# Metaformer layer on eight cores: expert weights folded by TensorE matmuls, w_out loaded late, four more tiles of products on ScalarE and GpSimd

## Chip, cores and metric

The kernel runs on all 8 cores of one Trainium2 chip. Each core computes 4 of the 32 images and no core talks to another. The metric is the device time in microseconds (us) of the slowest core. Before the change it is 431.79 us, the median of three runs (431.15 to 432.83).

A core has five engines with an instruction queue each: TensorE (PE in the profile; PEld is its weight load), VectorE (DVE), ScalarE (ACT), GpSimd (POOL) and SyncE (SP), which here only issues DMAs. They are tied together by semaphores.

## The reference, cut to what matters

```python
def layer(x):                                   # x: 32 x 64 x 64 x 128, float32
    h = layernorm(x, 1e-6)                      # over the 128 channels
    q, k, v = split(h @ w_qkv, 3)               # 4 heads of 32
    q = softmax(q, over the 32) / sqrt(32)      # per token and head
    k = softmax(k, over the 4096 tokens of an image)
    context = k^T @ (v / 4096)                  # per image and head, 32 x 32
    o = (q @ context) @ w_out + b_out
    x = x + layernorm(o, 1e-5) * ln_scale
    t = layernorm(x, 1e-5)                      # mixture of experts, top 2 of 8
    p, i = top_k(softmax(t @ router_w + router_b), 2); p = p / sum(p)
    y = sum over the two chosen e: p_e * (t @ expert_w[e] + expert_b[e])
    return x + y
```

All eight experts are computed for every token, and a gate of eight numbers per token, zero but for the chosen two, weighs them.

## The kernel before

A core's 16,384 tokens are 32 groups of 512 (index m), and a group is four tiles of 128 tokens (index t). Eight groups make an image. The work is a software pipeline written out by hand: the program runs through slots n = 0, 1, 2, ..., and in slot n each step is done for group m = n - LAG[step]. The table ORDER gives, for each phase of the program and each engine, the order in which that engine takes the steps of a slot. The phases are boot (slots 0 to 2), fill (3 to 7), r8 to r14 (one slot each, while more and more steps come in), main (15 to 33), drain (34 to 41) and tail (42 on). A step that is wanted waits on semaphores of the steps before it, so an engine whose next step isn't ready stands still with all that is queued behind it.

For this case the steps are these. `st1` (DVE) takes mean and variance of a group; `rlog`, `rexp`, `nmean` (ACT) make 1/sigma (tile rs) and the negated mean of all layernorms of a slot; `xn1` (POOL, L699) normalises; `x1t` (PE) transposes to PSUM; `hi1` (ACT, L512) and `lo1` (DVE) split the result in two float16 parts; `kt`, `ket`, `ctx` are the key projection, the transposed exponentials and the context sum. From slot 8 on q follows, from slot 11 the attention output `o` with its layernorm (`st3`, `x2`, `st2`, `xn2`), then the router (`rout`, `top`, ... `gate`), and 15 slots behind the input the experts.

**Experts.** `experts.t.h` are three float16 matmuls of 512 columns into one of three PSUM banks (px): half 0 holds experts 0 to 3 of tile t, half 1 experts 4 to 7. Half 1 of every tile is weighed by ACT (`prod`, four instructions at L605) into the tile prod, and POOL adds these up (`pairs` L751, `ysum` L759) and to the output (`y` L775). Half 0 is weighed and summed by DVE (`weigh`, four instructions at L1012). Of the last tile (t = 3), half 0 goes to ACT too (`prod3`, L616) for groups m < 20; POOL then sums 5 instead of 4 tiles (1280 and 640 columns instead of 1024 and 512) and does one more instruction (`sum3`, L766). From m = 20 on (ALL_ON_DVE = 20) DVE weighs it. The last group, m = 31, is summed by DVE itself (`finish`, L1023 to L1030), which waits for POOL's `y` of group 30.

**Weights (`prepare`).** x is multiplied by weights split in float16 parts, scaled so that the largest is 1024. For w_qkv this happens in slot 0: DVE takes the row maxima of wq, PE turns them (L344), DVE takes their maximum (row_max, L796), PE spreads it to all partitions (L346), DVE makes the scale, ACT and DVE make the two parts. Between the turn and L796 DVE's queue holds the row means of w_out and b_out (L793, L794), which wait for their loads and for that of ln_scale (all issued by ACT at the start, b_out and ln_scale broadcast to 128 partitions). For the experts the last channel of t is replaced by a constant that carries the bias (the channels sum to zero), so the weight's last row is subtracted from all rows, and the bias is put in its place: POOL subtracts in quarters (L676) in slots 2, 3, 3 and 4, from a second copy of expert_w's last row broadcast by a 512 KB DMA (we_last, L318), with a broadcast of the router's last row (wr_last, L320). L676 waits for all four of these loads (w_in). Then a DMA writes the biases (slot 5), DVE takes the maxima (slot 6), POOL scales (slot 9, L682), ACT rounds (slot 10), POOL takes the low part (slot 11, L688).

SP loads tiles 0 to 3 of x, then the expert weights, then the other tiles, each of which waits for an earlier `xn1`.

## Time and profile before

| | |
|---|---|
| time, median of 3 runs | 431.79 us |
| profiled execution, its own time | 431.64 us |
| its span (slowest core, core 3), the others | 429.9 us (427.7 to 429.9) |
| outside the span | 1.7 us |
| busy share PE, DVE, ACT, POOL | 91%, 93%, 78%, 83% |
| mean granted TensorE clock, core 3 | 0.975 |
| first expert matmul of group 0 | 88.3 us from the start |
| of group 20, of group 31 | 317.2 us, 416.6 us |

The span is the time from the first to the last instruction of the slowest core. The busy share of PE says little, as its matmuls overlap. Expert matmuls of successive groups start 11.4 us apart in the middle of the program, 10.2 us apart for groups 21 to 25, and then ever closer, down to 6.7 us for the last two.

### The profile page before, as it was taken

The page shows a single profiled execution, that of the slowest core. Times are in us where ns is not written, and L with a number is a line of the kernel's source. Part 1 is how long each engine was busy: PE and PEld are TensorE (multiplying, and loading weights), DVE is VectorE, ACT ScalarE, POOL GpSimd, SP SyncE. Part 2 cuts the span into 40 slices and gives each one's busy share as a digit, 9 for nine tenths or more (in the row PEclk, how much of TensorE's full clock was granted, in tenths as well). Part 3 has the DMA queues.
Part 4 walks back from the last instruction along what each step waited for, and adds up shares of the span by engine and source line. Part 5 has one row for each costly group of instructions (what it writes and reads, how often), then busy time and mean ns, then how long its engine had stood idle before and what let it go on. Part 6 is the DMA issues. An engine that isn't in the chain of part 4 may idle for free. (4 is left out here: it accounts for less than half of the span.)

```text
span 429.9 us, 10930 instructions; the slowest of 8 cores (427.7 to 429.9 us)
## 1 busy us (share of the span) xinstructions
PE 390.2 (91%) x2698; PEld 254.5 (59%) x2698; DVE 397.8 (93%) x1530; ACT 333.4 (78%) x1045; POOL 358.3 (83%) x568
## 2 busy tenths in 40 slices
PE   3479788789999999999999999999999999999883
PEld 3247666666666666666667666666665555544321
DVE  1669889999999999999999999999999999999987
ACT  1267756669998899999988999998887776777773
POOL 3188755549999899999998999998889888888973
PEclk9599899999999999999999999999999999999998
DMA  5723211000211112111111111000000000010011
GB/s 113 146 72 79 71 26 51 25 2 2 50 50 52 49 52 51 50 50 52 36 44 44 28 52 51 26 26 27 25 27 27 26 27 27 25 49 27 27 49 49
DMA packets 12369, 18.92 MB, mean 44 GB/s; under 512 B 1427, under 2 KB 4243, under 8 KB 12308
## 3 DMA queue, kind: packets, MB, share of 16 engines
q1 hardware_dynamic: 11728, 17.84, 14.5%
q10 hardware_dynamic: 580, 0.40, 0.6%
q8 instruction: 23, 0.38, 0.4%
q14 instruction: 38, 0.31, 0.3%
HBM read 9.84 MB, written 8.39 MB: 42 GB/s over the span
## 5 line engine op out<-in xcount | busy, mean ns | idle before, releaser
L605 ACT ACTIVATE prod<-px,gate 128x128 f32<-128x128 f32 x512 | 149.8, 399 | 14.0 <-PE px L481 12.7
L1012 DVE SCALAR_TENSOR_TENSOR acc<-px,gate,acc 128x128 f32<-128x128 f32 x324 | 110.5, 341 | 1.4
L479 PE MATMUL px<-we_h,x2h 128*128 128x512 f16 x256 | 96.9, 378 | 5.6 <-DVE acc L1012 4.5
L481 PE MATMUL px<-we_h,x2l 128*128 128x512 f16 x256 | 97.0, 379 | 0.0
L480 PE MATMUL px<-we_l,x2h 128*128 128x512 f16 x256 | 96.9, 379 | 0.0
L751 POOL TENSOR_TENSOR prod<-prod 128x1280 f32<-128x1280 f32 (+1 forms) x31 | 84.0, 2710 | 4.8 <-ACT prod L605 4.7
L699 POOL TENSOR_SCALAR xn<-xa,nmean,rs 128x128 f32<-128x128 f32 x128 | 55.6, 449 | 18.9 <-ACT rs L565 16.8
L716 POOL TENSOR_SCALAR xn<-x,nmean,rs 128x128 f32<-128x128 f32 x128 | 55.4, 448 | 1.0 <-ACT rs L565 1.0
L441 PE MATMUL pq<-mix,qt 128*128 128x256 f32 x224 | 54.6, 387 | 0.3
L479 PEld LDWEIGHTS px<-we_h,x2h 128*128 128x128 f16 x256 | 24.8, 97 | 39.8 <-issue 30.8
L359 PE MATMUL t<-ident,xn 128*128 128x128 f32 x256 | 40.0, 280 | 9.1 <-POOL xn L699 8.6
L441 PEld LDWEIGHTS pq<-mix,qt 128*128 128x128 f32 x224 | 40.6, 190 | 8.7 <-issue 3.0
L759 POOL TENSOR_TENSOR prod<-prod 128x640 f32<-128x640 f32 (+1 forms) x31 | 45.0, 1451 | 0.7
L481 PEld LDWEIGHTS px<-we_h,x2l 128*128 128x128 f16 x256 | 24.9, 97 | 30.3
L775 POOL TENSOR_TENSOR acc<-acc,prod 128x512 f32<-128x512 f32 x31 | 39.3, 1267 | 3.1 <-DVE acc L1012 0.6
L1012 DVE SCALAR_TENSOR_TENSOR acc<-px,gate,x 128x128 f32<-128x128 f32 x108 | 37.2, 344 | 3.3 <-PE px L481 2.5
L706 POOL TENSOR_TENSOR qn<-qe,qr 128x512 f32<-128x512 f32 x32 | 33.5, 1047 | 7.4 <-DVE qr L918 7.4
L359 PEld LDWEIGHTS t<-ident,xn 128*128 128x128 f32 x256 | 29.8, 144 | 16.3 <-POOL xn L699 10.5
L404 PE MATMUL t<-xn,ke 128*128 128x129 f32 x256 | 36.9, 287 | 1.7 <-ACT ke L533 1.1
L404 PEld LDWEIGHTS t<-xn,ke 128*128 128x128 f32 x256 | 32.1, 195 | 4.0 <-ACT ke L533 3.8
L886 DVE SCALAR_TENSOR_TENSOR x<-pq,rs,xa 128x128 f32<-128x128 f32 x112 | 33.8, 339 | 0.0
L480 PEld LDWEIGHTS px<-we_l,x2h 128*128 128x128 f16 x256 | 24.9, 97 | 10.3
(151 smaller groups left out, 938.9 us busy)
## 6 DMA issues: line engine op xcount, KB each, us to landing
xa<-in_x SPq DMA_DIRECT2D x32, 256.0 KB, 3.5
out<-acc SPq DMA_DIRECT2D x31, 256.0 KB, 2.3
prod<-in_L_ffn_expert_w SPq DMA_DIRECT2D x2, 512.0 KB, 9.7
out<-acc SPq DMA_DIRECT2D x2, 128.0 KB, 1.7
wq<-in_L_conv_w_qkv ACTq DMA_DIRECT2D x1, 192.0 KB, 3.4
wo<-in_L_conv_w_out ACTq DMA_DIRECT2D x1, 64.0 KB, 3.1
bo<-in_L_conv_b_out ACTq DMA_DIRECT2D x1, 64.0 KB, 6.4
ln_s<-in_L_conv_ln_scale ACTq DMA_DIRECT2D x1, 64.0 KB, 9.2
```

The source lines that it names most:

```text
L359: last = nc.tensor.transpose(dst[:, tile_of(t)], src(t), ident[:, :])
L404: last = mm(ctx_ps(m), ke[:, m % 2, tile_of(t)], xn1[:, m % XN, t, :], start=(t == 0), stop=(t == T - 1))
L441: last = mm(attention_banks(m)[:, t * 2 * P:(t + 1) * 2 * P], qt[:, m % 2, tile_of(t)], mix[:, b % 2, :], start=True, stop=True)
L479: mm(bank, hi, we_h[:, w], start=True, stop=False)
L480: mm(bank, hi, we_l[:, w], start=False, stop=False)
L481: mm(bank, lo, we_h[:, w], start=False, stop=True).then_inc(S["exps" if half else "expv"], 1)
L605: last = af(prod[:, m % 2, e, tile_of(t)], unit_bank(m, 2 * t + 1)[:, e * P:(e + 1) * P], ACT.Copy, scale=gate[:, m % 2, t, HALF + e:HALF ...
L699: last = gp.tensor_scalar(xn1[:, m % XN, t, 0:P], xa[:, m % XA, tile_of(t)], nmean[:, n % 2, LN1 + t:LN1 + t + 1], rs[:, n % 2, LN1 + t:LN ...
L716: last = gp.tensor_scalar(xn2[:, m % 2, tile_of(t)], x2[:, m % X2, tile_of(t)], nmean[:, n % 2, LN2 + t:LN2 + t + 1], rs[:, n % 2, LN2 + t ...
L751: gp.tensor_tensor(prod[:, r, 0:2, groups], prod[:, r, 0:2, groups], prod[:, r, 2:4, groups], ALU.add).then_inc(S["pairs"], 1)
L759: gp.tensor_tensor(prod[:, r, 0, groups], prod[:, r, 0, groups], prod[:, r, 1, groups], ALU.add).then_inc(S["ysum"], 1)
L1012: v.scalar_tensor_tensor(out=a, in0=unit_bank(m, 2 * t)[:, e * P:(e + 1) * P], scalar=gate[:, m % 2, t, e:e + 1], in1=x2[:, m % X2, tile_o ...
```

## The change

There are two parts, and new rows in ORDER for every phase but main.

1. Preparing the weights. The subtraction of the last row is a matmul with a 128 x 128 matrix `fold` (identity with -1 in the last row and 0 in the last column), and the bias comes in by a second matmul of one row; PE does this in quarters in slots 3 to 6 and leaves the result in PSUM. we_last and wr_last, POOL's subtraction and scaling, and ACT's bias DMAs are gone. ACT makes the rounded weights and the scaled ones (for the low part) straight from PSUM, in slot 9. w_out, b_out and ln_scale are loaded by SP behind the expert weights, their means are taken by DVE in slot 5, and POOL centres and scales them in slots 6 and 8. DVE's slot 0 no longer waits for them.
2. The tiles of weighing. Instead of groups 20 to 31, DVE weighs half 0 of the last tile only for groups 20, 21, 22, 23, 25, 27, 29 and 31. In groups 24, 26, 28 and 30 ACT and POOL do.

```diff
-PREPARE = dict(rows=(5, 6, 7, 8), wo=1, fold=(2, 3, 3, 4), cast=5, largest=6, top=7, scale=8, raw=9, high=10, mix=9, low=11, use=12)
-ALL_ON_DVE = 20
+PREPARE = dict(rows=(1, 2, 3, 7), mean=5, centre=6, wo=8, fold=(3, 4, 5, 6), largest=7, top=8, scale=9, high=9, mix=9, free=10, low=(10, 11, 11, 12), use=12)
+FOUR_ON_DVE = (20, 21, 22, 23, 25, 27, 29, 31)
 ORDER = {
     "boot": dict(
-        act=("nmean rlog rexp hi1 prepare"),
+        act=("hi1 rlog nmean rexp prepare"),
...
     "tail": dict(
-        pool=("xn2 pairs gb ysum gc gap y prepare gate sum3"),
+        pool=("xn2 prepare pairs gb ysum gc gap sum3 gate y"),
...
@@ sync
             sp.dma_start(wr[:, :], router_w).then_inc(S["w_in"], 16)
-            sp.dma_start(we_last.rearrange("c (e n) -> c e n", e=E),
-                         expert_w[:, P - 1, :].partition_broadcast(P)).then_inc(S["w_in"], 16)
-            sp.dma_start(wr_last[:, :], router_w[P - 1, :].partition_broadcast(P)).then_inc(S["w_in"], 16)
+            sp.dma_start(be[:, :], expert_b.rearrange("e n -> (e n)").unsqueeze(0)).then_inc(S["w_in"], 16)
+            sp.dma_start(br[:, :], router_b.unsqueeze(0)).then_inc(S["w_in"], 16)
+            sp.dma_start(wo[:, 0:P], w_out).then_inc(S["wo_in"], 16)
+            sp.dma_start(bo[:, 0:P], b_out.partition_broadcast(P)).then_inc(S["wo_in"], 16)
+            sp.dma_start(ln_s[:, :], ln_scale.partition_broadcast(P)).then_inc(S["wo_in"], 16)
@@ tensor
             def prepare(n):
+                for k, at in enumerate(PREPARE["fold"]):
+                    if n == at:
+                        if k == 0:
+                            pe.wait_ge(S["foldm"], 2)
+                            pe.wait_ge(S["zeroed"], 3)
+                            pe.wait_ge(S["w_in"], 16 * 4)
+                            mm(folded_wr, fold[:, :], wr[:, :], start=True, stop=False)
+                            mm(folded_wr, last_row[:, :], br[:, :], start=False, stop=True)
+                        quarter = slice(k * 2 * P, (k + 1) * 2 * P)
+                        mm(folded_we[:, quarter], fold[:, :], we[:, quarter], start=True, stop=False)
+                        mm(folded_we[:, quarter], last_row[:, :], be[:, quarter], start=False, stop=True).then_inc(S["folded"], 1)
@@ scalar
             def products_last(m):
-                if m < ALL_ON_DVE:
+                if m not in FOUR_ON_DVE:
...
                 if n == PREPARE["high"]:
-                    act.wait_ge(S["escaled"], 3)
-                    act.wait_ge(S["eraw"], 2)
-                    nc.scalar.copy(we_h[:, :], we).then_inc(S["ehigh"], 1)
-                    nc.scalar.copy(wr_h[:, :], wr[:, :]).then_inc(S["ehigh"], 1)
+                    act.wait_ge(S["escaled"], 2)
+                    af(we_h[:, :], folded_we, ACT.Copy, scale=wscale[:, 1:2])
+                    af(wr_h[:, :], folded_wr, ACT.Copy, scale=wscale[:, 2:3])
+                    af(we, folded_we, ACT.Copy, scale=wscale[:, 1:2])
+                    af(wr[:, :], folded_wr, ACT.Copy, scale=wscale[:, 2:3]).then_inc(S["ehigh"], 1)
@@ gpsimd
             def prepare(n):
-                for q, at in zip(quarters, PREPARE["fold"]):
-                    if n == at:
-                        pool.wait_ge(S["w_in"], 16 * 4)
-                        gp.tensor_tensor(we[:, q], we[:, q], we_last[:, q], ALU.subtract).then_inc(S["folded"], 1)
...
+                if n == PREPARE["centre"]:
+                    pool.wait_ge(S["centred"], 1)
+                    gp.tensor_scalar(mean_w[:, :], mean_w[:, :], 1.0 / P, None, ALU.mult).then_inc(S["centred"], 1)
+                    pool.wait_ge(S["centred"], 2)
+                    gp.tensor_scalar(wo[:, 0:P], wo[:, 0:P], mean_w[:, 0:1], None, ALU.subtract).then_inc(S["centred"], 1)
...
@@ vector
-            def split_wq_centre_wo():
+            def split_wq():
                 dve.wait_ge(S["wq_in"], 16)
                 v.tensor_reduce(wmax[:, 0:1], wq[:, :], op=ALU.max, axis=AX_X, apply_absolute_value=True).then_inc(S["qmaxed"], 1)
-                dve.wait_ge(S["wo_in"], 16 * 3)
-                v.tensor_reduce(mean_w[:, 0:1], wo[:, 0:P], op=ALU.add, axis=AX_X)
-                v.tensor_reduce(mean_w[:, 1:2], bo[:, 0:P], op=ALU.add, axis=AX_X).then_inc(S["centred"], 1)
                 dve.wait_ge(S["qturned"], 1)
                 v.tensor_reduce(row_max[0:1, 0:1], px[0:1, 2 * P:3 * P], op=ALU.max, axis=AX_X).then_inc(S["qtop"], 1)
...
             def weigh(m, t, e):
-                if t == T - 1 and m < ALL_ON_DVE:
+                if t == T - 1 and m not in FOUR_ON_DVE:
                     return
```

GpSimd's queue at the start, from the two masks to its fifth normalised group before (the names are out<-in, `xn` is the normalised x, `prod` holds the expert weights here):

```order
L659 AFFINE_SELECT head_mask<-ones 128x128
L662 AFFINE_SELECT head_mask<-head_mask 128x128
L699 TENSOR_SCALAR xn<-xa,nmean,rs 128x128 x8
L676 TENSOR_TENSOR prod<-prod 128x256
L699 TENSOR_SCALAR xn<-xa,nmean,rs 128x128 x4
L676 TENSOR_TENSOR prod<-prod 128x256 x2
L699 TENSOR_SCALAR xn<-xa,nmean,rs 128x128 x4
L676 TENSOR_TENSOR prod<-prod 128x256
L678 TENSOR_TENSOR wr<-wr,wr_last 128x8
L699 TENSOR_SCALAR xn<-xa,nmean,rs 128x128 x4
```

The same stretch in the changed kernel:

```order
L676 AFFINE_SELECT head_mask<-ones 128x128
L679 AFFINE_SELECT head_mask<-head_mask 128x128
L686 MEMSET x2h 128x512
L687 MEMSET x2l 128x512
L717 TENSOR_SCALAR xn<-xa,nmean,rs 128x128 x4
L686 MEMSET x2h 128x512
L687 MEMSET x2l 128x512
L717 TENSOR_SCALAR xn<-xa,nmean,rs 128x128 x8
L686 MEMSET x2h 128x512
L687 MEMSET x2l 128x512
L717 TENSOR_SCALAR xn<-xa,nmean,rs 128x128 x12
L690 TENSOR_SCALAR mean_w<-mean_w 128x2
```

The subtractions that stood between the second and the fifth group's normalisation are gone, and three pairs of memsets stand there in their place.

TensorE's queue in slots 1 to 3 before (`t<-ident,xn` is x1t, `px<-ident,ket` is ket, the rows that write pk or pq are kt):

```order
L359 MATMUL t<-ident,xn 128x128 x8
L390 MATMUL pk<-x1h,wq_h 128x512
L391 MATMUL pk<-x1h,wq_l 128x512
L392 MATMUL pk<-x1l,wq_h 128x512
L390 MATMUL pq<-x1h,wq_h 128x512
L391 MATMUL pq<-x1h,wq_l 128x512
L392 MATMUL pq<-x1l,wq_h 128x512
L359 MATMUL px<-ident,ket 128x128 x4
L359 MATMUL t<-ident,xn 128x128 x4
L404 MATMUL t<-xn,ke 128x129 x4
```

The same in the changed kernel, up to the transpose of slot 3:

```order
L397 MATMUL pk<-x1l,wq_h 128x512
L364 MATMUL t<-ident,xn 128x128 x4
L495 MATMUL pq<-wr,fold 128x8
L496 MATMUL pq<-br,last_row 128x8
L498 MATMUL px<-prod,fold 128x256
L499 MATMUL px<-be,last_row 128x256
L364 MATMUL px<-ident,ket 128x128 x4
L395 MATMUL pq<-x1h,wq_h 128x512
L396 MATMUL pq<-x1h,wq_l 128x512
L397 MATMUL pq<-x1l,wq_h 128x512
L364 MATMUL t<-ident,xn 128x128 x4
```

The first fold stands ahead of slot 3's ket, kt and x1t; it is the instruction that now waits for the expert weights.

GpSimd's last two slots before (sums of groups 29 and 30):

```order
L751 TENSOR_TENSOR prod<-prod 128x2x512
L728 TENSOR_TENSOR oh<-oh,e 128x4x8
L759 TENSOR_TENSOR prod<-prod 128x512
L733 TENSOR_TENSOR oh<-oh 128x4x8
L775 TENSOR_TENSOR acc<-acc,prod 128x512
L741 TENSOR_TENSOR gate<-oh,r 128x32
L751 TENSOR_TENSOR prod<-prod 128x2x512
L759 TENSOR_TENSOR prod<-prod 128x512
L775 TENSOR_TENSOR acc<-acc,prod 128x512
```

The same in the changed kernel:

```order
L769 TENSOR_TENSOR prod<-prod 128x2x512
L746 TENSOR_TENSOR oh<-oh,e 128x4x8
L777 TENSOR_TENSOR prod<-prod 128x512
L751 TENSOR_TENSOR oh<-oh 128x4x8
L759 TENSOR_TENSOR gate<-oh,r 128x32
L793 TENSOR_TENSOR acc<-acc,prod 128x512
L769 TENSOR_TENSOR prod<-prod 128x1280
L777 TENSOR_TENSOR prod<-prod 128x640
L784 TENSOR_TENSOR acc<-prod,x 128x128
L793 TENSOR_TENSOR acc<-acc,prod 128x512
```

The gate of the last group moves ahead of the sum of group 29, and the sums of group 30 are one tile wider, with one instruction more.

## Rows read from the trace of the kernel before

**Rows 1.** Timeline of core 3: start us, length us, engine, line, what; idle and releaser.
```profile
5.47 0.42 PE L344 MATMUL px<-ident,wmax 128*1 128x128 f32 x1
...
11.80 0.27 DVE L796 TENSOR_REDUCE row_max<-px 1x1 f32<-1x128 f32 x1
...
18.85 0.30 ACT L565 ACTIVATE rs<-lnv,ln_xs 128x4 f32<-128x4 f32 x1
...
22.35 0.73 POOL L676 TENSOR_TENSOR prod<-prod 128x256 f32<-128x256 f32 x1 [4.61 <-DMA wr_last<-in_L_ffn_router_w]
...
23.06 1.73 POOL L699 TENSOR_SCALAR xn<-xa,nmean,rs 128x128 f32<-128x128 f32 x4
...
26.43 1.73 POOL L699 TENSOR_SCALAR xn<-xa,nmean,rs 128x128 f32<-128x128 f32 x4 [0.26 <-ACT rs L565]
```

**Rows 2.** Timeline of core 7, the same places.
```profile
8.03 0.27 DVE L796 TENSOR_REDUCE row_max<-px 1x1 f32<-1x128 f32 x1
...
15.06 0.30 ACT L565 ACTIVATE rs<-lnv,ln_xs 128x4 f32<-128x4 f32 x1
...
20.36 1.73 POOL L699 TENSOR_SCALAR xn<-xa,nmean,rs 128x128 f32<-128x128 f32 x4
```

**Rows 3.** Core 3: SP's issue of router_w, its time to landing.
```profile
8.39 0.80 SPq L317 DMA_DIRECT2D wr<-in_L_ffn_router_w  x1
...
wr<-in_L_ffn_router_w SPq DMA_DIRECT2D x1, 4.0 KB, 7.8
```

**Rows 4.** Core 3, line L309: x's tile 1, issued at 4.2 us.
```profile
DMA to landing us min/median/max: 8.2/8.2/8.2
```

**Rows 5.** Windows, core 3: busy us of PE, PEld, DVE, ACT, POOL; clock, DMA share.
```profile
10.00:20.00 10.00, 3.83 (x13) 2.37 (x13) 5.20 (x20) 2.85 (x9) 1.94 (x4) 0.50 0.76 149
...
50.00:60.00 10.00, 8.86 (x63) 6.45 (x60) 7.17 (x18) 6.25 (x13) 6.40 (x11) 0.83 0.23 54
```

**Rows 6.** A transpose of four tiles in the timeline; the page's group of float32 matmuls.
```profile
17.80 1.11 PE L359 MATMUL t<-ident,xn 128*128 128x128 f32 x4 [4.05 <-POOL xn L699]
...
L441 PE MATMUL pq<-mix,qt 128*128 128x256 f32 x224 | 54.6, 387 | 0.3
```

**Rows 7.** Windows of the drain and the tail, core 3, columns as in rows 5.
```profile
348.00:358.00 10.00, 9.31 (x64) 5.29 (x63) 9.95 (x42) 7.18 (x24) 8.25 (x13) 1.00 0.08 28
...
402.60:410.00 7.40, 6.55 (x42) 2.93 (x41) 6.82 (x34) 5.75 (x20) 7.40 (x12) 1.00 0.10 38
410.00:416.60 6.60, 5.78 (x25) 1.82 (x23) 5.75 (x19) 5.26 (x18) 5.77 (x8) 1.00 0.11 40
```

**Rows 8.** Groups of the page: busy us, mean ns | idle before.
```profile
L605 ACT ACTIVATE prod<-px,gate 128x128 f32<-128x128 f32 x512 | 149.8, 399 | 14.0 <-PE px L481 12.7
L1012 DVE SCALAR_TENSOR_TENSOR acc<-px,gate,acc 128x128 f32<-128x128 f32 x324 | 110.5, 341 | 1.4
```

**Rows 9.** POOL's groups by shape.
```profile
L751 POOL TENSOR_TENSOR prod<-prod 128x1280 f32<-128x1280 f32 x20 | 58.1, 2903 | 2.7 <-ACT prod L605 2.6
...
L759 POOL TENSOR_TENSOR prod<-prod 128x640 f32<-128x640 f32 x20 | 31.0, 1550 | 0.2
L751 POOL TENSOR_TENSOR prod<-prod 128x1024 f32<-128x1024 f32 x11 | 25.9, 2358 | 2.2 <-ACT prod L605 2.2
L759 POOL TENSOR_TENSOR prod<-prod 128x512 f32<-128x512 f32 x11 | 14.0, 1271 | 0.6
L766 POOL TENSOR_TENSOR acc<-prod,x 128x128 f32<-128x128 f32 x20 | 9.2, 462 | 0.0
```

**Rows 10.** Timeline of core 3, the end.
```profile
418.12 2.35 POOL L751 TENSOR_TENSOR prod<-prod 128x1024 f32<-128x1024 f32 x1 [1.33 <-ACT prod L605]
...
421.98 1.27 POOL L775 TENSOR_TENSOR acc<-acc,prod 128x512 f32<-128x512 f32 x1 [0.17 <-DVE acc L1012]
...
422.22 1.58 DVE L1023 TENSOR_TENSOR prod<-prod 128x512 f32<-128x512 f32 x1
...
426.06 0.68 DVE L1023 TENSOR_TENSOR prod<-prod 128x512 f32<-128x512 f32 x1
```

215 lines of the change are left out of this document (106 added, 109 removed).

## The prediction

> **What bounds the kernel now.** I read the cores first (spans 427.7 to 429.9 us: no core stands out), then the windows, then the timeline of the start and of the end. The windows show three regimes. From about 90 to 310 us DVE and PE are busy all the time and a group takes 11.4 us; ORDER's row for main is untouched, so I take that stretch as it is. At the end DVE is busy 9.95 of 10 us while GpSimd is at 8.25 and ScalarE at 7.18 [rows 7]. At the start nobody is busy: 5.20 us of DVE and 1.94 us of GpSimd in the ten us from 10 to 20 [rows 5].
>
> The start is a chain of waits. PE has turned the row maxima of w_qkv at 5.89 us, but DVE reads them only at 11.80, behind the loads of w_out, b_out and ln_scale [rows 1]. That looks like the bottleneck, and it isn't the last one. On core 7 the same instruction runs at 8.03, 3.8 us earlier, and the rs of group 2 follows it by the same 7.0 us (15.06; on core 3 18.85), yet group 2 is normalised at 20.36, only 2.7 us before core 3's 23.06 [rows 1, 2]. What ends last is GpSimd's first subtraction: it stands in the queue ahead of group 2's normalisation and waits for wr_last, the last of four weight loads, until 22.35 [rows 1]. From there a group takes 3.37 us (23.06 to 26.43), and GpSimd waits for rs: the loop is xn1, transpose, hi1, rs.
>
> **The start, step by step.** Both waits go. DVE's maximum comes at 5.9 instead of 11.80. Tile 1 of x then has to be there: it landed at 4.2 + 8.2 = 12.4 [rows 4], while ln_scale's broadcast was on the same engines. With the broadcasts behind it I expect about 9.5, and keep 12.4 as the other end. Group 1 is normalised one statistics-and-rs step behind, at about 10.6 (14 at the late end). The new boot order puts hi1 ahead of rs, so group 2 follows by xn1 1.73, transpose 1.11, hi1 0.6, rs 0.3 and some 0.6 of gaps, 4.3 in all: 15 us (18), against 23.06.
>
> What is late next is the load itself, now on PE. The first fold stands ahead of slot 3's ket, kt and x1t and waits for router_w and the two short bias loads. router_w landed at 8.39 + 7.8 = 16.2 [rows 3], with more in front of it than it will have; I use 14 to 16.2. A float32 matmul of 256 columns costs 54.6 / 112 = 0.49 us at the full clock (two of the 224 rows each) [rows 6], so the first fold is 2 x 0.49 and two tiny ones, 1.1 us, and 2.1 at half clock. The granted clock from 10 to 20 us was 0.50, the 1.2 GHz level, after a stretch in which PE did nothing [rows 5]. Then come ket, kt and x1t. A transpose of four tiles took 1.11 us at that level [rows 6]; counting the three jobs as such a transpose each gives 3.3 us, or 1.7 at the full clock. hi1, rs and the gaps are 1.4. That puts group 3's normalisation between 14 + 1.1 + 1.7 + 1.4 = 18.2 and 16.2 + 2.1 + 3.3 + 1.4 = 23.0; I take 21.2, nearer the late end because the clock was low, 5.2 us earlier than 26.43.
>
> Three folds of 0.98 us follow in slots 4 to 6. The loop is not bound by PE, which has most of a us spare in it; I charge 0.25 each, 0.7 in all (nothing to 3 us). For the ramp (slots 8 to 14): GpSimd loses four subtractions (0.73 each), the scaling and one row of small ones and gains seven short instructions, neither near its limit; ScalarE gets one more pass over 1024 columns in slot 9, about 1 us, beside idle time; DVE loses some 1.6 us of w_out work in slots 0 and 1, part of which sat in the chain already counted. DVE has 2.83 us idle between 50 and 60 [rows 5], which the new orders may use or widen. I take a gain of 0.5 (from a loss of 2.5 to a gain of 3). **Sum of the start: 5.2 - 0.7 + 0.5 = 5.0 us earlier at the first expert matmul, with ends at 0 and 9.** The late w_out must be there in slot 5 and mixed in slot 11; at 30 us and 50 us it has ample time, so I price it at nothing. Its broadcasts stand ahead of tile 4 on SP's queue, which the half-megabyte broadcast that goes stood ahead of before, so tile 4 should not be later.
>
> As to the clock, the Trainium skill ("TensorE: Matmul & The Clock Gate", HAM oscillation) says that an idle PE is put back to its low clock and must earn the high one again. The trace agrees (0.50 from 10 to 20 us). It speaks against putting float32 matmuls into a thin stretch, and it is one of the rivals below.
>
> **The end, step by step.** Each of groups 24, 26, 28 and 30 takes four instructions of 0.341 us from DVE, about 1.45 us with their spacing, gives ScalarE four of 0.399 [rows 8], and gives GpSimd 2.903 - 2.358 + 1.550 - 1.271 + 0.462 = 1.29 us [rows 9].
> - Group 24, where a group takes 10.2 us and DVE 9.95 of 10: GpSimd 8.25 + 1.29 and ScalarE 7.18 + 1.6 fit, PE's 9.31 comes near. Gain 1.1.
> - Group 26, at 9 us per group: GpSimd is already near 9 of 10. Gain 0.4.
> - Group 28: GpSimd sums it between 402.6 and 410, where it is busy 7.40 of 7.40 and DVE 6.82 [rows 7]. The 1.29 us lengthens GpSimd's slot; the gate moved ahead of y in the new tail takes about the same back from the chain. Gain 0 (loss 1.3).
> - Group 30: DVE has four instructions less before group 31. But ScalarE's 5.26 of 6.60 grows to 6.9 [rows 7], and GpSimd's sums of group 30, which start at 418.12 on ScalarE's last product and end at 423.25 [rows 10], grow to 6.4 us. `finish` waits for them. Gain 0.5 (loss 1.5 to gain 1.4).
>
> **Sum of the end: 2.0 us, with ends at a gain of 4 and a loss of 2.**
>
> GpSimd and DVE also meet. At 422.22 DVE's L1023 took 1.58 us beside GpSimd's L775, and 0.68 alone at 426.06 [rows 10]. The Trainium skill ("SBUF — State Buffer", Who interferes with whom) has it that a DVE instruction with two SBUF inputs contends with a GpSimd instruction that reads SBUF, and that one with at most one such input does not. The trace agrees: the weighing instructions, one of whose inputs is PSUM, keep their 0.34 us beside a busy GpSimd. By this rule, moving work from them to GpSimd costs DVE nothing but in `finish`, where a wider sum of group 30 can hold it longer. That is in the loss of 1.5 above.
>
> **Sum.** 431.64 (the profiled execution: 429.9 of span and 1.7 around it) - 5.0 - 2.0 = **424.6 us**. The profiled execution lies 0.15 us under the median of 431.79, which changes nothing.
>
> **Rivals.**
> - *The start gives more, and the ramp too.* If router_w lands at 14, PE's clock stays at the full level, and the new orders close DVE's idle time in the ramp, the start gives 8.5 and the end 3: 431.64 - 11.5 = 420.1. For it: on core 7 rs of group 2 is there at 15.06 with two waits still in the way. Against it: on core 3 the clock was low for those ten us. Chance 0.20.
> - *GpSimd bounds the end.* Groups 28 and 30 cost their 1.29 us each on an engine that is busy 7.40 of 7.40, and the gains at 24 and 26 are 0.5 together, so the end loses 2: 431.64 - 5.0 + 2.0 = 428.6. For it: [rows 7]. Against it: the gate goes ahead of y, and ScalarE, not GpSimd, starts the last sum. Chance 0.14.
> - *The start is given back.* The head start is lost when the chain through context, mix and attention output binds in slots 8 to 12, as tuned orders fit one timing only, and only 1.5 us of it and nothing at the end stay: 430.1. For it: DVE's 2.83 idle us there are waits on such a chain. Against it: that chain starts from work which itself starts earlier. Chance 0.09.
> - *Slower: PE at 1.2 GHz bounds the fill.* At that level a slot of the fill costs PE ket, kt, x1t and the context sum, four jobs counted as 1.11 each, and a fold of 1.95: 6.4 us against a loop of 3.37. From more than two such slots on the gain of 7 is gone; with four of them the time is 431.64 - 7.0 + 4 x 3.0 = 436.6. For it: the clock of 0.50 [rows 5]. Against it: PE so busy did not keep the low clock later in this trace. Chance 0.04.
>
> The forecast has the remaining 0.53. Half a per cent, 2.2 us, is about what a measurement of this kernel can tell from no change. The forecast, the first two rivals and a little of the third lie beyond it: faster 0.88, same 0.08 (most of the third), slower 0.04. The forecast's own range is 422 to 427; for 8 in 10 I add most of the first two rivals: 419.8 to 429.0.
>
> **What would show it.** In the profile after: the maximum of w_qkv's rows near 6 us with no wait for ln_scale ahead of it; group 2 normalised near 15 us and group 3 near 21; PE's first fold waiting for a weight load, ending before 18; the first expert matmul at 83 instead of 88.3; 229 us from there to group 20 as before; and from the expert matmuls of group 20 to the end 110.7 instead of 112.7. A first expert matmul later than 87 would make the start wrong, an unchanged stretch behind group 20 the end. A granted clock of 0.5 for more than 7 us after 20 us would speak for the last rival.

## The result, and the profile after

The changed kernel takes 429.46 us (median of 5 runs, 428.74 to 429.88) against 431.79 us (431.15 to 432.83, 5 runs) for the kernel before: a ratio of 0.994, 95% interval 0.992 to 0.996. The gain is 2.3 us; the prediction said 7.2 and 424.6 us, with a range up to 429.0. The direction was right. The size, and the range, were not. The kernels' times are medians of executions in which no die's cores ran longer at a lower granted clock; some executions did (3 of 8 of z1 below, at 479 to 488 us).

The times of the slowest core in both profiled executions, us from the start:

| | before (core 3) | after (core 7) | difference | predicted |
|---|---|---|---|---|
| maximum of w_qkv's rows | 11.8 | 6.5 | -5.3 | -5.9 |
| group 2 normalised | 23.1 | 14.7 | -8.4 | -8 |
| group 3 normalised | 26.4 | 20.6 | -5.8 | -5.2 |
| group 7 normalised | 40.1 | 35.8 | -4.3 | -4.5 |
| group 0's first expert matmul | 88.3 | 84.5 | -3.8 | -5.0 |
| from there to group 20's | 229.0 | 229.3 | +0.3 | 0 |
| from there to the end | 112.7 | 113.9 | +1.3 | -2.0 |

So the start gave most of what was said, and the end cost time instead of giving some. On all eight cores the last stretch takes 112.6 to 112.7 us before and 113.8 to 114.1 after, so it is no matter of one core.

The page of the kernel after, its busy shares and its chain of waits by engine:

```profile
PE 394.1 (92%) x2718; PEld 259.5 (61%) x2718; DVE 393.6 (92%) x1510; ACT 338.4 (79%) x1063; POOL 359.1 (84%) x571
...
PE 69%; DVE 17%; issue 7%; ACT 4%; POOL 1%; DMA 1%; DVEq 0%; ACTq 0%
```

DVE has lost 16 weighings and stands at 92% of a shorter span all the same. The timeline of core 7 at the start, the lines that answer to [rows 1]:

```profile
6.05 0.37 PE L349 MATMUL px<-ident,wmax 128*1 128x128 f32 x1 [0.37 <-DVE wmax L811]
6.46 0.28 DVE L813 TENSOR_REDUCE row_max<-px 1x1 f32<-1x128 f32 x1 [0.46 <-PE px L349]
...
13.23 0.44 PE L495 MATMUL pq<-wr,fold 128*128 128x8 f32 x2
...
14.12 1.22 PE L498 MATMUL px<-prod,fold 128*128 128x256 f32 x2
14.69 1.73 POOL L717 TENSOR_SCALAR xn<-xa,nmean,rs 128x128 f32<-128x128 f32 x4 [2.42 <-ACT rs L580]
15.27 1.22 PE L499 MATMUL px<-be,last_row 1*128 1x256 f32 x2
16.42 1.11 PE L364 MATMUL px<-ident,ket 128*128 128x128 f32 x4
...
18.61 1.06 PE L364 MATMUL t<-ident,xn 128*128 128x128 f32 x4
...
20.59 1.73 POOL L717 TENSOR_SCALAR xn<-xa,nmean,rs 128x128 f32<-128x128 f32 x4 [3.24 <-ACT rs L580]
21.16 0.60 PE L498 MATMUL px<-prod,fold 128*128 128x256 f32 x2
```

Both old waits are gone: DVE reads the turned maxima 0.4 us after PE starts on them, and GpSimd waits for rs alone. From 13.23 on PE works without a gap until the transposes of group 2 at 18.61, and every instruction takes about twice what it takes later (L498 1.22 against 0.60, the transposes 1.06 to 1.11 against 0.60 to 0.66): PE is at its 1.2 GHz level. On core 6, where the same instructions take as long, the granted clock reads 0.50 from 10 to 18 us.

The windows of core 7, for [rows 5] and [rows 7] (busy us of PE, PEld, DVE, ACT, POOL; clock, DMA share, GB/s); the last three are the ten us before group 24's expert matmuls, then about those from group 29's to group 30's and from there to group 31's:

```profile
10.00:20.00 10.00, 9.12 (x29) 5.80 (x30) 4.47 (x10) 3.58 (x13) 4.39 (x10) 1.00 0.86 121
50.00:60.00 10.00, 7.81 (x56) 5.99 (x55) 8.25 (x22) 5.10 (x16) 5.67 (x9) 1.00 0.08 26
344.40:354.40 10.00, 8.85 (x64) 5.48 (x63) 9.89 (x43) 7.44 (x24) 8.08 (x13) 1.00 0.07 26
399.80:407.20 7.40, 6.79 (x43) 2.97 (x42) 6.44 (x36) 6.34 (x23) 7.16 (x9) 1.00 0.10 37
407.20:413.90 6.70, 5.98 (x25) 1.97 (x24) 5.21 (x18) 5.27 (x20) 6.62 (x11) 1.00 0.10 39
```

Before group 31, DVE went from 5.75 to 5.21 and GpSimd from 5.77 to 6.62 of about 6.7 us. The distance from group 30's first expert matmul to group 31's hardly changed (6.75 and 6.67 us on the median core): what group 30 costs comes behind it.

### The profile page after: what moved, and what is told of

Its sections match the earlier page's. It is cut to its first block, busy times and chain, and to the rows that moved or that the text cites. A ratio compares the mean times of both kernels' runs of the same rounds, so it can differ in the third digit from the quotient of the medians.

```text
span 427.7 us, 10973 instructions; the slowest of 8 cores (426.1 to 427.7 us)
## 1 busy us (share of the span) xinstructions
PE 394.1 (92%) x2718; PEld 259.5 (61%) x2718; DVE 393.6 (92%) x1510; ACT 338.4 (79%) x1063; POOL 359.1 (84%) x571
## 3 DMA queue, kind: packets, MB, share of 16 engines
q1 hardware_dynamic: 10980, 17.51, 13.8%
## 4 chain that ended last, share of the span: by engine, by line
PE 69%; DVE 17%; issue 7%; ACT 4%; POOL 1%; DMA 1%; DVEq 0%; ACTq 0%
PE t L364 11%; PE px L484 10%; PE pq L446 10%; PE px L485 10%; PE px L486 10%; DVE acc L1021 6%; PE t L409 6%; DVE st L867 3%; DVE t L995 1%; PE pk L395 1%; ACT prod L620 1%; PE pq L381 1%; PE pk L397 1%; PE pk L396 1%; PE pq L383 1%
## 5 line engine op out<-in xcount | busy, mean ns | idle before, releaser
L1021 DVE SCALAR_TENSOR_TENSOR acc<-px,gate,acc 128x128 f32<-128x128 f32 x312 | 105.8, 339 | 1.5
L769 POOL TENSOR_TENSOR prod<-prod 128x1280 f32<-128x1280 f32 (+1 forms) x31 | 86.2, 2780 | 3.6 <-ACT prod L620 3.6
L777 POOL TENSOR_TENSOR prod<-prod 128x640 f32<-128x640 f32 (+1 forms) x31 | 45.9, 1482 | 0.1
L793 POOL TENSOR_TENSOR acc<-acc,prod 128x512 f32<-128x512 f32 x31 | 39.5, 1275 | 2.5
L1021 DVE SCALAR_TENSOR_TENSOR acc<-px,gate,x 128x128 f32<-128x128 f32 x104 | 35.7, 344 | 6.2 <-PE px L486 5.3
L364 PEld LDWEIGHTS t<-ident,xn 128*128 128x128 f32 x256 | 30.4, 145 | 13.3 <-POOL xn L717 3.9
```

Source lines behind the costliest of these rows:

```text
L364: last = nc.tensor.transpose(dst[:, tile_of(t)], src(t), ident[:, :])
L769: gp.tensor_tensor(prod[:, r, 0:2, groups], prod[:, r, 0:2, groups], prod[:, r, 2:4, groups], ALU.add).then_inc(S["pairs"], 1)
L777: gp.tensor_tensor(prod[:, r, 0, groups], prod[:, r, 0, groups], prod[:, r, 1, groups], ALU.add).then_inc(S["ysum"], 1)
L1021: v.scalar_tensor_tensor(out=a, in0=unit_bank(m, 2 * t)[:, e * P:(e + 1) * P], scalar=gate[:, m % 2, t, e:e + 1], in1=x2[:, m % X2, tile_o ...
```

## The experiments

In all of them the stretches are read off the same instructions. The columns are medians over the eight cores: group 0's first expert matmul (start), group 20's to group 24's, 24's to 31's, 31's to the end, and the last three together; the ratio is to the kernel before on the same chip. The runs went over several chips, on which the kernel before took 431.4 to 433.0 us, so medians of different rows compare less well than ratios and stretches.

| kernel | start | 20-24 | 24-31 | 31-end | 20-end | median us | ratio (95%) |
|---|---|---|---|---|---|---|---|
| before | 87.8 | 40.7 | 58.6 | 13.3 | 112.6 | 431.79 | 1 |
| after | 84.3 | 40.4 | 59.7 | 13.8 | 113.9 | 429.46 | 0.994 (0.992-0.996) |
| e1 | 83.7 | 40.4 | 60.9 | 12.5 | 113.8 | 429.32 | 0.994 (0.992-0.996) |
| e2 | 83.8 | 41.2 | 58.8 | 13.3 | 113.2 | 428.51 | 0.992 (0.990-0.994) |
| e3 | 84.3 | 41.2 | 62.6 | 15.2 | 119.1 | 434.28 | 1.006 (1.004-1.008) |
| b1 | 88.5 | 40.7 | 58.9 | 13.3 | 112.9 | 433.32 | 1.004 (1.002-1.006) |
| v1 | 84.7 | 40.4 | 59.7 | 12.5 | 112.6 | 428.66 | 0.990 (0.988-0.992) |
| d1 | 84.5 | 40.7 | 57.8 | 12.9 | 111.4 | 427.12 | 0.986 (0.984-0.989) |
| s1 | 83.1 | 41.2 | 58.8 | 13.3 | 113.2 | 428.12 | 0.989 (0.987-0.991) |
| s2 | 87.6 | 41.2 | 58.8 | 13.2 | 113.2 | 432.14 | 0.998 (0.997-1.000) |
| v2 | 82.1 | 40.4 | 59.6 | 12.5 | 112.5 | 427.97 | 0.992 (0.990-0.993) |
| f1 | 81.6 | 40.4 | 59.6 | 12.5 | 112.5 | 427.03 | 0.990 (0.988-0.992) |
| m1 | 84.2 | 40.4 | 59.6 | 13.2 | 113.3 | 428.89 | 0.994 (0.993-0.996) |
| m2 | 84.3 | 40.4 | 60.2 | 12.5 | 113.1 | 428.63 | 0.993 (0.992-0.995) |
| p1 | 84.3 | 40.9 | 59.7 | 12.5 | 113.1 | 428.71 | 0.994 (0.991-0.996) |
| p2 | 84.5 | 63.7 | 72.0 | 12.5 | 148.2 | 474.51 | 1.100 (1.098-1.103) |
| p3 | 84.3 | 52.4 | 66.3 | 12.5 | 131.2 | 453.76 | 1.052 (1.049-1.054) |
| p4 | 82.4 | 40.4 | 59.6 | 12.5 | 112.6 | 428.48 | 0.993 (0.990-0.996) |

The stretches of the end repeat within 0.2 us from core to core (but for e3, p2 and p3), while the start spreads over 1.2 to 3.3 us, in v2 over 5.1; so the end is read from the stretches and not from the medians.

### The end: lists or tiles (e1, e2, e3)

Three kernels take the changed kernel's two end parts apart: e1 has the new order lists with no tile moved, e2 the old lists (drain and tail) with none moved, e3 the old lists with the four tiles moved.

```diff
-FOUR_ON_DVE = (20, 21, 22, 23, 25, 27, 29, 31)
+FOUR_ON_DVE = (20, 21, 22, 23, 24, 25, 26, 27, 28, 29, 30, 31)   # e1, e2
     "drain": dict(...), "tail": dict(...)                        # e2, e3: the kernel before's
-        pool=("xn2 pairs gb ysum gc gap y prepare gate sum3"),   # e3: tail, sum3 ahead of y
+        pool=("xn2 pairs gb ysum gc gap sum3 y prepare gate"),
```

> The changed kernel (429.46 us, 1.2 us slower than before from the expert matmuls of group 20 to the end: 113.9 against 112.7) with DVE weighing half 0 of the last tile in all of groups 20 to 31 again; the new orders of every phase stay. Theory A (the moved tiles cost: GpSimd and ScalarE are the ones waited for at the end): group 20 to the end falls to 112.2 or less, 427.9 in all. Theory B (the moved tiles gain what they were to gain, and the new orders of drain and tail lose it): 2 us slower than the changed kernel, 431.5, with 116 us behind group 20.

> The changed kernel with the whole end of before: orders of drain and tail and all of groups 20 to 31 on DVE. Both theories: the start keeps its 3.8 us and the end is that of before (112.7 us behind group 20), 431.8 - 3.8 = 428.0 us. If it is 429.5, part of the start's gain is lost whatever the end looks like.

> The changed kernel with the orders of drain and tail of before (GpSimd's tail with sum3 ahead of y, as it must be), and with half 0 of the last tile of groups 24, 26, 28 and 30 on ScalarE and GpSimd. Theory A: slower than the kernel with the old end by 1.5 to 3 us (GpSimd gets 1.29 us more in slots where it is busy all the time, and group 30's sums end later): 430. Theory B: faster than it by 2 us, 426.

With no tile moved the new lists take 113.8 us for the end and the old ones 113.2: the new lists alone lose 0.6. They gain 0.8 up to group 24 and 0.8 behind group 31, and lose 2.1 between. In the old lists the moved tiles cost 5.8 us. Neither theory on e1 came out, e2's end is 0.5 longer than both theories had it, and e3 lost about twice what theory A said. A loss of 0.3 us more stands ahead of group 20: its expert matmuls run in slot 35, and the new lists begin at slot 34. From group 0's to group 20's it is 229.0 us in e1 and 228.7 in e2, and nearly all of it is between groups 19 and 20 (11.0 after 10.7).

The waits of e3 from 395 to 411 us say how the moved tiles cost so much in the old lists (engine, line, what it waited for: us in total, times, the longest):

```profile
DVE acc L1021 <- PE px L486: 3.9, 3, 2.3
...
PE px L484 <- ACT prod L631: 2.0, 1, 2.0
```

L631 is ScalarE's weighing of a moved tile. In the old tail's list for ScalarE `prod3` stands last, so the bank stays full, PE waits 2 us for it, and DVE 2.3 us for PE. The tiles can't be moved in the old lists; the new ones have a price of their own, which I had put at nothing.

### Which of the four tiles pays (v1, m1, m2, and the two side by side)

```diff
-FOUR_ON_DVE = (20, 21, 22, 23, 25, 27, 29, 31)
+FOUR_ON_DVE = (20, 21, 22, 23, 25, 27, 29, 30, 31)               # v1: group 30 back on DVE
+FOUR_ON_DVE = (20, 21, 22, 23, 25, 27, 28, 29, 30, 31)           # m2: 28 too
     "tail": dict(...)                                            # m1: as m2, with the old tail's lists, sum3 ahead of y
```

> The changed kernel (429.46) with only the last moved tile taken back: DVE weighs half 0 of the last tile of group 30 as well, ScalarE and GpSimd keep those of 24, 26 and 28. Theory G30: with the new orders the moved tiles brought the expert matmuls of group 31 forward by 1.3 us (413.9 against 415.2), and the tile of group 30 then gave 1.4 back, as its products and its 1.3 us wider sums stand between group 31's last products and the end. Then 1.0 to 1.4 us less, 428.2. Rival: the gain before group 31 comes from group 30's own tile as well (DVE relieved right ahead of it), and nothing changes, 429.3 to 429.5.

> The changed kernel with only groups 24 and 26 moved off VectorE (28 and 30 kept on it), and with the kernel before's order lists for the last slots (42 on; GpSimd's has sum3 ahead of y). Beside its twin with the new lists for these slots. From the sums so far (new lists against old, all tiles on VectorE: 0.3 us gained and lost again within slots 34 to 41, and 1.0 lost up to group 31's experts against 0.7 gained after it), theory A says that the old lists of the last slots are worth 0.3 us at most: 112.7 to 113.1 from group 20's first expert matmul to the end here. Rival B (the old lists need moved tiles kept away from the end, and then lose nothing): 112.0 to 112.4, with group 31's first expert matmul a microsecond sooner than in the twin and no more time after it.

> The changed kernel with only groups 24 and 26 moved off VectorE (28 and 30 kept on it), new order lists everywhere. What is group 28's move worth? With 24, 26 and 28 moved the stretch from group 20's first expert matmul to the end took 112.6 us, with none 113.8. Theory A (each of the three is worth the same, 0.4 us): 113.0. Rival B (28's move costs as 30's does, since its products reach GpSimd among the closing sums): 112.2. Rival C (28's is the one that pays): 113.5.

From e1 (none) to m2 (24 and 26) the end shortens from 113.8 to 113.1, with 28 it is 112.6, and with 30 it is 113.9 again. Groups 24 and 26 gain 0.7 together, 28 gains 0.5, 30 loses 1.3. The distances between groups part the first two: from e1 to m2 the one from 25 to 26 falls by 0.35 us, and those from 27 to 29 by 0.37 together, so each of the two tiles gave about 0.4. m1 stands at 113.3, 0.2 to 0.3 behind m2, so the new tail's lists are worth that much also without the two late tiles; both theories on m1 missed a little, A by less. If the two add, the new lists of slots 34 to 41 lose 0.8 behind group 20's first expert matmul.

The 1.3 us of group 30 can be read off the timelines. First the changed kernel (core 7), then v1 (core 1):

```profile
413.59 1.17 ACT L631 ACTIVATE prod<-px,gate 128x128 f32<-128x128 f32 x4
...
414.60 2.38 ACT L620 ACTIVATE prod<-px,gate 128x128 f32<-128x128 f32 x8
...
414.90 0.38 PE L484 MATMUL px<-we_h,x2h 128*128 128x512 f16 x1 [0.19 <-ACT prod L631]
...
415.87 2.88 POOL L769 TENSOR_TENSOR prod<-prod 128x1280 f32<-128x1280 f32 x1 [1.07 <-ACT prod L620]
...
415.94 0.38 PE L484 MATMUL px<-we_h,x2h 128*128 128x512 f16 x1 [0.23 <-ACT prod L620]
...
418.83 1.54 POOL L777 TENSOR_TENSOR prod<-prod 128x640 f32<-128x640 f32 x1
...
420.45 0.45 POOL L784 TENSOR_TENSOR acc<-prod,x 128x128 f32<-128x128 f32 x1
...
420.73 0.73 DVE L1032 TENSOR_TENSOR prod<-prod 128x512 f32<-128x512 f32 x1
...
421.04 1.54 POOL L793 TENSOR_TENSOR acc<-acc,prod 128x512 f32<-128x512 f32 x1
421.49 1.37 DVE L1035 TENSOR_TENSOR prod<-prod 128x256 f32<-128x256 f32 x1
422.89 0.42 DVE L1039 TENSOR_TENSOR acc<-acc,prod 128x256 f32<-128x256 f32 x1
```

```profile
415.94 2.36 POOL L769 TENSOR_TENSOR prod<-prod 128x1024 f32<-128x1024 f32 x1 [0.59 <-ACT prod L620]
...
418.37 1.27 POOL L777 TENSOR_TENSOR prod<-prod 128x512 f32<-128x512 f32 x1
...
419.81 1.27 POOL L793 TENSOR_TENSOR acc<-acc,prod 128x512 f32<-128x512 f32 x1 [0.17 <-DVE acc L1021]
...
420.86 0.77 DVE L1032 TENSOR_TENSOR prod<-prod 128x512 f32<-128x512 f32 x1
...
421.66 0.43 DVE L1035 TENSOR_TENSOR prod<-prod 128x256 f32<-128x256 f32 x1
422.12 0.42 DVE L1039 TENSOR_TENSOR acc<-acc,prod 128x256 f32<-128x256 f32 x1
```

Group 31's first expert matmul is at 413.90 in the first and 414.4 in the second. Two things follow it. ScalarE does the four moved instructions (1.17 us) ahead of group 31's tiles, then two of these back to back, and PE waits for its banks: the first closing sum L1032 starts 6.8 us behind group 31's first expert matmul instead of 6.4. And GpSimd's last sum ends at 422.58 instead of 421.08. L1035 runs beside it in the changed kernel and takes 1.37 us, in v1 it comes behind it and takes 0.43. L1039, the next one, starts 2.16 us after L1032 instead of 1.26. That makes 0.4 + 0.9 = 1.3.

Two things share the 0.9, and no run parts them. L1039 waits for L793 by semaphore, as `finish` waits for group 30's `y`; and L1035 meets L793 in SBUF, the contention of [rows 10]. An estimate from the lines: with L1035 at its 0.43 us and L793 at the 1.27 it has in v1, L793 would end at 422.31 and L1039 start near 422.35, still 0.4 later after L1032 than in v1. So the wait is worth some 0.4, and contention at most the other 0.5. The Trainium skill ("SBUF — State Buffer", Who interferes with whom) has a DVE instruction with two SBUF inputs contend with a GpSimd instruction that reads SBUF, and the order of issue decide which one is held up; the trace agrees, as L793 began 0.45 us ahead of L1035, which took three times as long.

The kernels with and without group 30's move, side by side on one chip, no edit beyond v1's:

> The changed kernel as it is, on one chip with its twin that keeps group 30's last tile on VectorE. The stretch from group 20's first expert matmul to the end 113.8 to 114.0 us; ratio to the kernel before 0.993 to 0.995.

> The changed kernel with group 30's last tile kept on VectorE, beside the changed kernel as it is. If the profile's account of the end holds, 112.6 us from group 20's first expert matmul to the end and a median 1.0 to 1.5 us lower than its twin's. Rival: the difference was between chips, and here the two lie within 0.5 us.

Medians of 429.62 and 428.45 us, ratios of 0.994 (0.992-0.997) and 0.991 (0.988-0.993) to the kernel before; 113.9 and 112.6 us for the end on the median core. The profile's 1.3 us are there, and the medians differ by 1.2 us, as expected; the rival is out. v1 is the best plain version: the changed kernel less group 30's move.

### How much of DVE's time is on the path (d1)

On e2, three of the four weighings of the last tile are cut to 8 of 128 columns in groups 20 to 31, so those columns of the output lack these experts.

```diff
+                wide = 8 if m >= 20 and t == T - 1 and e else P
-                a = acc[:, m % 4, tile_of(t)]
+                a = acc[:, m % 4, t * P:t * P + wide]
```

> The kernel with the new start and the old end (428.51), with work left out: of half 0 of the last tile of groups 20 to 31 DVE's second to fourth instruction do 8 of 128 columns. That takes some 0.7 us per group off DVE, 8 us in all, puts nothing on any other engine and moves no instruction. If DVE is what bounds groups 20 to 26 (my prediction's step), the expert matmuls go from 10.2 to 9.5 us apart there and the time falls by 6 to 8 us, to 421 or 422. If a chain that goes round through PE, the statistics of the attention output, ScalarE and back bounds them, they stay at 10.0 to 10.2 us and the time falls by 2 us or less, most of it behind group 30.

Its groups of DVE by shape (us busy, mean ns of one | idle before):

```profile
L1022 DVE SCALAR_TENSOR_TENSOR acc<-px,gate,acc 128x128 f32<-128x128 f32 x288 | 98.2, 341 | 1.1
...
L1022 DVE SCALAR_TENSOR_TENSOR acc<-px,gate,acc 128x8 f32<-128x8 f32 x36 | 7.7, 214 | 0.3
```

Thirty-six instructions became 0.127 us shorter, 4.6 us in all, and the end 1.9 us shorter (113.2 to 111.4). Four tenths of DVE's saved time reach the end, though DVE is busy 9.9 of 10 us there. For a DVE bound I had expected 6 to 8 us, having taken the narrow instruction for nearly free; a bound by DVE alone would have given at most the 4.6. The 1.9 is the size that the other theory said (2 us or less), but not its place: groups 21 to 26 are 0.2 us closer each, and only 0.4 comes behind group 31. What takes the rest, the loop through the other engines' queues or something else, isn't shown. The moved tiles of groups 24, 26 and 28 are alike: 12 instructions of 0.34, 4.1 us, gave 1.2. Weighings in a row start 0.26 us apart in the trace, as their records overlap (330.33 and 330.59 us on core 3 of the kernel before), so they took about 3.1 us of DVE's time rather than 4.1, and four tenths of that is again 1.2.

### Where the new lists lose (p1, p2, p3)

All on e1. p1 gives slots 38 to 41 the kernel before's lists again; p2 gives slots 34 to 41 the old list of VectorE alone, p3 that of TensorE alone.

```diff
-    (34, 'drain'), (42, 'tail')
+    (34, 'drain'), (38, 'drain_b'), (42, 'tail')                  # p1; drain_b is the kernel before's drain
     "drain": dict(... dve=(...) ...)                              # p2: dve row of the kernel before; p3: pe row
```

> The changed kernel's lists with all of the last twelve groups on VectorE, and in slots 38 to 41 the kernel before's lists in place of the new ones. With the new lists throughout: 40.4 us from group 20's first expert matmul to group 24's, 60.9 from there to group 31's, 12.5 to the end (113.8 in all); with the old ones from slot 34 on 41.2, 58.8 and 13.2 (113.2). Theory A (the new lists gain in slots 34 to 37 and lose in 38 to 41, each by its own): 40.4, 59.8 and 12.5, 112.7 in all. Rival B (what they gain up to group 24 is borrowed, work put off to a later slot, and must be paid back): the gain goes at group 24 to 28 whatever the lists there, 113.5 to 114 in all.

> The changed kernel's lists with all of the last twelve groups on VectorE, and in slots 34 to 41 the kernel before's list for VectorE alone. Theory A (VectorE is the engine busiest there, so its list makes the difference): near the time of the old lists, 112.9 or less from group 20's first expert matmul to the end. Rival B (the lists of TensorE and ScalarE fit their own VectorE list, and a mix fits neither): 115 or more. Rival C (VectorE's list makes no difference): 113.8 as with all new.

> The changed kernel's lists with all of the last twelve groups on VectorE, and in slots 34 to 41 the kernel before's list for TensorE alone. Theory A (VectorE's list makes the difference): 113.8 from group 20's first expert matmul to the end, as with all new. Rival B (a mix of lists fits neither): 115 or more. Rival C (it is TensorE's list, which in the new one puts attend and the context's work behind the last experts): 113.0 or less.

p1's end takes 113.1, between A's 112.7 and B's 113.5. The old lists of slots 38 to 41 give 0.7 back, and half a us of the gain up to group 24 goes with them (40.9, after 40.4). As group 24's expert matmuls run in slot 39, slots 38 and 39 lie ahead of them, so this doesn't tell a gain that was borrowed from one that the lists of these slots made. p2 and p3 tell of the lists what no sum of instructions can: one engine's list out of step with the others' costs 34 and 17 us behind group 20's first expert matmul, and 45 and 24 us of the kernel's time, both rivals B. Waits between 322 and 362 us, first e1, then p2:

```profile
POOL gap L741 <- DVE top L989: 4.6, 3, 1.6
...
PE px L484 <- DVE acc L1021: 1.2, 4, 0.3
```

```profile
POOL gap L741 <- DVE top L989: 13.0, 2, 6.5
...
PE px L484 <- DVE acc L1021: 10.0, 5, 2.4
```

PE waits for a bank up to 2.4 us at a time instead of 0.3. So no single engine's list can be named as the one that loses; the lists of a phase are one thing.

### The start: which wait was the last one (b1)

The kernel before, with w_out's means, centring and scaling taken from slots 0 and 1 to slot 4:

```diff
-PREPARE = dict(rows=(5, 6, 7, 8), wo=1,
+PREPARE = dict(rows=(5, 6, 7, 8), wo=4,
             def split_wq_centre_wo():
-                dve.wait_ge(S["wo_in"], 16 * 3)
-                (the two reductions to mean_w, centring and scaling: now in scale_wo)
```

> The kernel before, with DVE's means, centring and scaling of w_out and b_out moved from slots 0 and 1 to slot 4, so that DVE's maximum of w_qkv no longer stands behind their loads; nothing else is changed. Theory F (the subtraction on GpSimd that waits for wr_last ends last): the maximum moves from 11.8 to 6 us, group 2's normalisation stays at 23, the time stays at 431.8 (-0.5 to +0.5). Rival W (the wait for w_out's loads was what the change took away): group 2's normalisation near 17, time 3 to 4 us shorter, 428.

```profile
16.04 0.30 ACT L565 ACTIVATE rs<-lnv,ln_xs 128x4 f32<-128x4 f32 x1
...
22.25 0.72 POOL L676 TENSOR_TENSOR prod<-prod 128x256 f32<-128x256 f32 x1 [6.70 <-DMA wr_last<-in_L_ffn_router_w]
22.96 1.74 POOL L699 TENSOR_SCALAR xn<-xa,nmean,rs 128x128 f32<-128x128 f32 x4
```

The rs of group 2 is there at 16.04 instead of 18.85, and the normalisation starts at 22.96, 0.1 earlier than before (on the median core 21.7 after 22.6), as GpSimd now waits 6.7 us for wr_last. This is the prediction's reading of [rows 1, 2], shown: the long wait for ln_scale was worth 0.8 us at most by itself, and the fold's load was the last one. The time that theory F gave, 431.8, was missed: in slot 4, with the moved work, a group takes 4.2 us instead of 3.4, and the kernel is slower by 0.4%.

### The start: TensorE at its low rate (f1, s1, s2, v2, p4)

f1 is v1 without the expert biases' matmuls in the folds, so the biases are missing from the result:

```diff
-                        mm(folded_we[:, quarter], fold[:, :], we[:, quarter], start=True, stop=False)
-                        mm(folded_we[:, quarter], last_row[:, :], be[:, quarter], start=False, stop=True).then_inc(S["folded"], 1)
+                        mm(folded_we[:, quarter], fold[:, :], we[:, quarter], start=True, stop=True).then_inc(S["folded"], 1)
```

> The changed kernel with group 30's last tile kept on VectorE, and in each of the four folds the second matmul (last_row by the expert biases, 2 instructions of 256 columns) left out, so that the biases are missing from the expert weights. It asks whether TensorE's folds stand on the path of the fill. Theory A (they do: the trace's chain is unbroken TensorE work in slots 3 to 6): 1.15 us less at the first fold at half rate and 0.52 less at each of the other three, so group 4 comes 1.2 sooner (24.2 instead of 25.4), group 7 up to 2.7 sooner, and the first expert matmul 1.5 to 2.5 sooner than 85.1. Rival B (the slots' period of 3.6 us is set by another engine or by the chain through ScalarE's casts): group 7 less than 0.7 sooner and the first expert matmul within 0.5 of 85.1.

On the median core group 3 is normalised at 18.7 instead of 20.7, group 7 at 32.8 instead of 35.9, and the first expert matmul comes at 81.6 instead of 84.7. That is theory A. Of the 3.1 us, 0.7 is there before the first fold starts (12.6 instead of 13.3 on the median core; it starts at 12.7 to 13.3 in the kernels without this edit), so the eight instructions, some 2.7 us of PE, gave 2.5: 1.3 at the first fold and 1.1 at the other three. The folds stand on the path, all four of them.

s1 puts matmuls that nobody reads into PE's waits of slots 0 and 1 (on e2), s2 moves the fold behind x1t in the fill (on e2), v2 is v1 with s1's matmuls, and p4 is v2 with the two biases loaded first.

```diff
+            def keep_warm(k):
+                for _ in range(k):
+                    mm(t1[:, 0:P], ident[:, :], ones[:, :], start=True, stop=True)   # k = 1, 3, 5 at three places
-        pe=("prepare cv cturn mixp ket kt x1t ctx"),                                 # s2, fill
+        pe=("cv cturn mixp ket kt x1t prepare ctx"),
             load(2)
+            (be and br)                                                              # p4, from behind wr
             load(3)
```

> The kernel with the new start and the old end (428.51), with nine more matmuls of 128 columns that write an unused PSUM bank: one and three in the waits of slot 0, five behind the first transpose. PE ran at half rate from 8 to 21 us (a transpose of four tiles 1.11 us, the first fold 3.2 us). Theory C (the low rate costs, as PE bounds slots 3 to 6): PE keeps 2.4 GHz, the first fold takes 1.6 us, group 3 is normalised at 18 instead of 20.5, and the time falls by 1.5 to 3 us, to 426. Rival L: the chain behind waits for loads or ScalarE, less than 0.5 us.

> The kernel with the new start and the old end (428.51), with PE's fold in slots 3 to 7 behind the transpose of the slot instead of ahead of ket, kt and x1t. Theory P (the fold stands in the loop xn1, transpose, hi1, rs): slots 4 to 6 go from 3.6 to 3.4 us, slot 3 loses the 3.2 us of the first fold from its path, and the time falls by 1.5 to 3 us. Rival Q: PE has too little idle time in a slot of 3.4 us for the fold's 1.05 wherever it stands, and the gain is under 0.5 us.

> The changed kernel with group 30's last tile kept on VectorE (groups 24, 26 and 28 still moved), and with 1, 3 and 5 extra 128-column matmuls of ident and ones into an unused bank while TensorE waits in the first two slots. If the two gains add up: group 3's normalised rows 0.9 us sooner than without the extra matmuls (20.9 before them), first expert matmul 0.8 sooner than 85.1, and 112.6 us from group 20's first expert matmul to the end as without them; a span near 426.0 and a ratio near 0.988. If they don't add (the casts or the products of the first groups, and no longer TensorE, set the fill), the first expert matmul stays at 85 and the ratio at 0.990.

> The changed kernel with group 30's last tile kept on VectorE, the extra matmuls in the first two slots, and the loads of the two biases (be, br) issued ahead of the fourth group's load and of the expert weights, no longer behind them. Without that the first fold began at 11.8 to 14.0 us by core and the first expert matmul of group 0 at 79.9 to 85.1 (median 82.1); the slowest core waited 1.6 us for the bias, and TensorE was at half rate from there on. Theory A (the late landing leaves TensorE idle, and that core alone then falls to the low rate for longest): the first fold begins at 11.8 to 12.8 on all cores, the slowest core's first expert matmul comes at 82 to 83.5, the ratio is 0.985 to 0.987. Rival B (the fall to the low rate doesn't hang on that wait, as it also came on cores that began to fold at 12.3 to 13.0): the slowest core stays at 83.5 to 85, the ratio at 0.989 to 0.992.

In s1 the median core normalises group 3 at 18.4 instead of 20.2 us, but group 7 at 34.3 instead of 35.0, and the first expert matmul gains 0.8: more than rival L said, less than theory C. In s1, v2 and p4 the transposes of groups 0 and 1 take 0.66 us instead of 1.11 on core 7, and then the cores part. Windows of v2 (columns as above), first core 6, then core 7:

```profile
12.00:14.00 2.00, 1.85 (x10) 1.07 (x9) 1.26 (x3) 1.78 (x5) 0.67 (x2) 1.00 0.76 19
14.00:16.00 2.00, 2.00 (x15) 1.52 (x16) 0.80 (x2) 1.25 (x5) 1.99 (x5) 1.00 0.90 125
16.00:20.00 4.00, 4.00 (x28) 3.02 (x28) 2.78 (x7) 2.89 (x9) 1.73 (x4) 1.00 0.59 155
```

```profile
12.00:14.00 2.00, 0.44 (x4) 0.20 (x2) 0.91 (x2) 1.52 (x5) 0.31 (x1) 1.00 0.88 22
14.00:16.00 2.00, 1.94 (x8) 1.38 (x8) 0.45 (x2) 0.25 (x1) 2.00 (x6) 0.79 0.93 84
16.00:20.00 4.00, 4.00 (x16) 2.69 (x15) 0.91 (x2) 1.28 (x5) 0.34 (x1) 0.50 0.48 161
```

The rows show the granted clock at 0.50, the 1.2 GHz level, from 16 to 20 us on core 7, and 16 matmuls where core 6 does 28. Core 7 had waited before it, for a bias of one row:

```profile
14.06 0.36 PE L503 MATMUL pq<-wr,fold 128*128 128x8 f32 x2 [1.62 <-DMA br<-in_L_ffn_router_b]
```

Three cores of v2 (0, 3 and 6) keep the high rate through the folds and have their first expert matmul at 79.9 to 80.8; core 7 has it at 85.1. In this execution the median core gains 2.6 us over v1's and the slowest none, and the time is the slowest core's. In the other three executions of v2 the longest span is 425.1 to 425.6 us, in v1's six it is 426.4 to 427.5; so it gains something, on other chips, but the ratio is 0.992 where 0.988 was expected. p4 was to bring the slowest core in. Its folds begin at 12.2 to 13.4 us on all cores, on five of them still after a wait of 0.3 to 0.8 us, now for router_w. Core 1, the last, has waited 0.7, is at the low rate by 14.0 and has its expert matmul at 84.3: rival B on the whole, though the wait was shortened and not removed. What makes a core keep the high rate is left open.

s2 missed. Group 3 comes at 19.0 instead of 20.2 on the median core, as the fold no longer stands ahead of it, but group 4 at 26.7 instead of 24.2. Timeline of its core 7:

```profile
19.45 1.22 PE L498 MATMUL px<-prod,fold 128*128 128x256 f32 x2
...
25.64 0.60 PE L498 MATMUL px<-prod,fold 128*128 128x256 f32 x2
```

In the changed kernel the second fold at 21.16 is at the high rate already. In s2 PE was busy only 4.48 of the 6 us from 14 to 20, against 6.00 in the changed kernel, and on five cores the low rate lasted until about 25. That the folds in the queue's front kept PE busy enough for the high rate is argued from this and not shown. Nor is it all of the loss: on the three cores that were at the high rate by 19 us (0, 2 and 4) groups 3 to 7 come no later than in the twin, and the first expert matmul at 85.0 to 85.6, 1.2 to 1.8 us later than the median of the twin; that part of the loss begins behind group 7 and stays open.

## Why the prediction was wrong, step by step

- **The waits at the start: right, with one lucky sum.** The maximum at 6.5 (6), group 2 at 14.7 (15), group 3 at 20.6 (21.2). b1 showed that the load of wr_last, and not the wait for ln_scale, was the last one. But the way to group 3 has two misses that cancel in part. I had the first fold wait for router_w until 14 to 16.2 and take 1.1 to 2.1 us; it started at 13.2, and took 3.2, until it ended at 16.5 (the two tiny matmul pairs are 0.9 of it, the large ones 1.2 each). No wait for a load ahead of it is recorded on seven of the changed kernel's cores, and 0.3 us on core 6; in v2 it is up to 1.6.
- **The three later folds: mis-sized.** I charged 0.25 us each because PE seemed to have most of a us spare in the loop. From group 3's normalisation to group 7's the kernel before takes 13.7 us and the changed one 15.2, so 1.5 instead of 0.7, and f1 shows that most of the fold's own length passes to the fill (2.5 of some 2.7 us, all four folds taken together).
- **The ramp: wrong sign, small.** I took a gain of 0.5; from group 7's normalisation to the first expert matmul it is 48.7 instead of 48.2, a loss of 0.5. What of it belongs to ScalarE's added pass and what to the lists wasn't tried. A further 0.3 went between there and group 20, where I had written no change; e1 and e2 show that it is a cost of the new lists of slots 34 and 35. Start and middle together gave 3.5 instead of 5.0.
- **The end: the failing step.** Its sum of 2.0 had four terms for tiles and none for the lists. Measured: groups 24 and 26 gain 0.35 and 0.37 (I had 1.1 and 0.4), group 28 gains 0.5 (0), group 30 loses 1.3 (a gain of 0.5), and the new lists lose 0.6 (0) besides the 0.3 ahead of group 20. The last 0.6 is the difference between e2 and the kernel before, which have the same end lists and tiles: 0.36 of it appears between groups 22 and 23 (10.55 us instead of 10.19), the rest between 26 and 27 and between 20 and 21. There the engines do the same steps in the same order in both kernels, and the 0.36 begins with a pause of DVE of 0.40 us ahead of one weighing, on every core, where the kernel before has 0.05. What makes it pause stays open. Sum: 0.6 + 0.6 - 0.7 - 0.5 + 1.3 = 1.3. It meets the measured 1.3 because each kernel is one step from the next, not as a proof of the terms; taken in another order they differ, as e3 shows. Terms near 0.5 us are also no larger than such a pause.
- **The reasoning behind group 30** named the right mechanism, ScalarE and GpSimd late and `finish` held, gave it the bound of a 1.5 us loss, and then chose a gain because DVE had four instructions less. The 1.3 lies near that bound. [Rows 7, 10] had the engine that mattered: with the tile moved, L1039 can't start before GpSimd's last sum ends (422.58), and DVE's four instructions less are worth nothing there. In v1 that sum ends 1.0 us before L1039 starts, and holds nothing up.
- **DVE at 9.95 of 10 us was read as a bound.** d1 and the moved tiles show that about 0.4 of a saved us comes out, and the four weighings of a tile, taken as 1.45 us with their spacing, start only 0.26 us apart and take 1.0. By both, group 24 would have been put at 0.4 and not at 1.1; it gave 0.35.
- **The rivals.** "The start is given back" has the nearest time, 430.1, with the wrong reason: it is out, as 3.8 stayed. "GpSimd bounds the end" had a loss of 2 there and 428.6, nearly as near, and the right place; it was right in mechanism for group 30, wrong for 28, and I gave it 0.14. "PE at 1.2 GHz bounds the fill" has its mechanism in the rows, in one slot and not in four.

## What to carry to other kernels

An engine that is busy 99% of the time in a pipeline of in-order queues isn't the bound by that alone: here an edit gave about four tenths of the time that it took off that engine, and the full price wants an experiment first. Order lists of several engines are one object; when they are made anew for a moved piece of work, give the lists a term of their own in the sum, and look at the last group by itself, where the work that was moved to a helper engine is waited for. Where the slowest of several cores is the metric, an edit that helps the median core by 2.6 us can leave the slowest one where it was, as in v2's profiled execution.

## What the runs showed of the hardware that was not expected

- In the changed kernel the row of the granted clock says 1.00 from 10 to 20 us on seven cores, while the 256-column float32 pair takes 1.22 us there and 0.60 from 21 us on. On core 6 it takes as long and the row says 0.50 until 18 us. The durations, not the clock's row, told the rate at the start of the program.
- The same program on eight cores held TensorE's granted clock at 1.00 through the folds on three cores (v2) and lost it on five, and the spread of the first expert matmul grew from 1.9 us (v1, 83.1 to 85.1) to 5.1 (79.9 to 85.1).
- A weighing instruction of 8 columns takes 214 ns, of 128 columns 341 ns.
- Moving the w_out work alone made the kernel slower though the maximum that had waited for it came 5.9 us earlier on core 3 (b1, a ratio of 1.004).
- Two programs whose four engines do the same steps in the same order between groups 22 and 23 differ there by 0.36 us on all cores (e2 and the kernel before), beginning with a pause of VectorE of 0.40 us.
